# Cached attention: the value matmuls of a slot's second key tile are issued after the third's scores, beside the third's

**Trace summary.** One profiled execution on the slowest core, in us unless ns is written; L12 is line 12 of the kernel. 1 busy time (PEld: TensorE's weight loads), 2 busy tenths in 40 slices (PEclk: granted clock), 3 DMA queues, 4 the chain that ended last, 5 costly groups with the idle time before them and its releaser, 6 DMA issues.

```text
span 432.5 us, 7505 instructions
## 1 busy us (share of the span) xinstructions
PE 392.5 (91%) x2879; PEld 207.7 (48%) x2879; DVE 286.1 (66%) x694; ACT 240.4 (56%) x363; POOL 38.7 (9%) x39
## 2 busy tenths in 40 slices
PE   7987977899998999799988889789999999999896
PEld 3664633436785777556655345123333343332445
DVE  4466645842476564565568386997799999855665
ACT  1426553385234334557666743747666655778655
POOL 3930020000000100010002000120000000010020
PEclk9999999999999999999999999899999999999999
DMA  7800000000000001300100000000000000000001
GB/s 236 364 6 15 2 2 0 0 2 0 2 0 7 10 2 37 98 2 14 38 2 3 21 17 14 2 1 3 23 0 14 12 2 0 2 1 2 1 2 49
DMA packets 9128, 10.87 MB, mean 25 GB/s; under 512 B 3819, under 2 KB 8069, under 8 KB 8709
## 3 DMA queue, kind: packets, MB, share of 16 engines
q1 hardware_dynamic: 9093, 10.39, 7.5%
HBM read 7.45 MB, written 0.52 MB: 18 GB/s over the span
## 4 chain that ended last, share of the span: by engine, by line
PE 68%; DVE 16%; ACT 8%; issue 4%; DMA 2%; SPq 1%; POOL 1%; DVEq 0%; ACTq 0%; POOLq 0%
PE one L579 8%; PE one L814 7%; PE pair L560 6%; DVE Mn L1057 5%; PE one L551 4%; PE one L478 3%; PE pair L828 3%; PE one L828 3%; PE one L885 2%; PE one L483 2%; PE one L549 2%; PE one L794 2%; PE one L494 2%; PE pair L483 2%; PE pair L622 2%
## 5 line engine op out<-in xcount | busy, mean ns | idle before, releaser
L1482 ACT ACTIVATE big<-pair 128x1024 f32<-128x1024 f32 (+1 forms) x80 | 79.0, 1021 | 38.6 <-PE pair L560 38.2
L1057 DVE TENSOR_REDUCE Mn<-one 128x1 f32<-128x512 f32 x128 | 80.5, 684 | 13.4 <-PE one L551 13.3
L551 PE MATMUL one<-kw,qst 128*128 128x512 f16 x128 | 42.8, 386 | 6.6 <-DVE Mn L1057 6.0
L579 PE MATMUL one<-big,vst 128*32 128x512 f32 (+1 forms) x320 | 43.5, 616 | 0.7 <-ACT PT L1465 0.6
L560 PE MATMUL pair<-qst,kw 128*128 128x512 f16 x128 | 37.6, 382 | 0.1
L1721 POOL TENSOR_TENSOR rstd<-veps,neghalf 128x4 f32<-128x4 f32 x12 | 12.6, 1054 | 258.8 <-DVE veps L1011 258.8
L1361 DVE TENSOR_TENSOR big<-one,params 128x512 f32<-128x512 f32 x32 | 21.6, 687 | 19.9 <-PE one L868 19.8
L814 PEld LDWEIGHTS one<-params,big 128*128 128x128 f32 x256 | 30.7, 192 | 4.0 <-issue 3.8
L814 PE MATMUL one<-params,big 128*128 128x128 f32 x256 | 31.0, 275 | 0.0
L1346 DVE TENSOR_TENSOR big<-one,big 128x512 f32<-128x512 f32 x24 | 15.5, 687 | 21.7 <-PE one L847 21.7
L551 PEld LDWEIGHTS one<-kw,qst 128*128 128x128 f16 x128 | 12.4, 97 | 33.1 <-DVE Mn L1057 19.5
(11 more groups left out here) (300 smaller groups left out, 754.4 us busy)
## 6 DMA issues: line engine op xcount, KB each, us to landing
kw<-kst SPq DMA_DIRECT2D x64, 32.0 KB, 1.8
params<-par_dram SPq DMA_DIRECT2D x1, 1408.0 KB, 14.4
params<-par_dram SPq DMA_DIRECT2D x1, 1116.0 KB, 10.0
params<-par_dram SPq DMA_DIRECT2D x1, 1024.0 KB, 11.7
params<-par_dram SPq DMA_DIRECT2D x1, 904.0 KB, 6.6
halves<-half_dram SPq DMA_DIRECT2D x1, 800.0 KB, 8.1
params<-par_dram SPq DMA_DIRECT2D x1, 526.0 KB, 15.2
X<-x_dram SPq DMA_DIRECT2D x2, 256.0 KB, 3.1
```

Of the source, the lines that this page charges most:

```text
L551: pe.matmul(t.ap, q, kw[:, j % KR, g], start=True, stop=True).then_inc(t.filled, 1)
L579: mm = pe.matmul(t.ap[32 * g:32 * g + 32], window(vst[0:nk, b, k], 4 * g + s), big[0:nk, 2 * buf + g % 2], start=first, stop=last)
L1057: v.tensor_reduce(dst, src, AX.X, ALU.max).then_inc(t.drained, 1)
L1482: a.activation(big[0:nk, 2 * buf:2 * buf + 2], t.wide[0:nk], ACT.Exp, scale=SCALE).then_inc(t.drained, 1)
```

**Timings so far.**

| | before |
|---|---|
| time, median of 3 runs | 435.27 us (434.3 to 437.82) |
| profiled execution: its own time, span | 434.28 us, 432.5 us |
| TensorE matmuls busy | 392.5 us (91%) |
| VectorE busy | 286.1 us (66%) |
| ScalarE busy | 240.4 us (56%) |
| value matmuls, L579, 320 instructions | 43.5 us |
| maxima, VectorE L1057, 128 of 512 columns | 80.5 us |
| exponentials, ScalarE L1482, 80 | 79.0 us |

**Reference program.**

```python
def _L1_xattn_ref(x, cache_k, cache_v, cache_len, wq, wk, wv, wo, bo):
    ...
    k = jnp.concatenate([past_k, k_new], axis=1)
    v = jnp.concatenate([past_v, v_new], axis=1)
    ...
    scores = jnp.einsum('bhqd,bhkd->bhqk', qh, kh) / np.sqrt(hd).astype(np.float32)
    ...
    attn = jax.nn.softmax(scores, axis=-1)
    out = jnp.einsum('bhqk,bhkd->bhqd', attn, vh)
    out = out.transpose(0, 2, 1, 3).reshape(B, T, C)
    return out @ wo.T + bo
```

**Patch.**

`PARTS` maps a half to the range of key tiles whose value matmuls follow it; 11 is half 1 of the next slot. Before, tile `k - 1` followed half `2k + 1`: tiles 0, 1, 2, 3, 4 after the halves 3, 5, 7, 9, 11. Now tiles 1 and 2 both follow half 7, and nothing follows half 5. The matmuls, their order among themselves, and the work of the other engines are the same.

```diff
+        PARTS = {3: (0, 1), 7: (1, 3), 9: (3, 4), 11: (4, 5)}
...
+            def sums(j, k0, k1):
+                keys = key_tiles("e")
+                for k in range(k0, k1):
+                    values("e", j, *keys[k][:2], k == 0, k + 1 == len(keys))
...
-                    if gp == 1 and k >= 1:
-                        values("e", j, *keys[k - 1][:2], k == 1, False)
-                    if n == 1 and j >= 1:
-                        values("e", j - 1, *keys[-1][:2], len(keys) == 1, True)
+                    if n in PARTS:
+                        sums(j, *PARTS[n])
+                    if n + 2 * len(keys) in PARTS and j >= 1:
+                        sums(j - 1, *PARTS[n + 2 * len(keys)])
...
-                    values("e", B * SL - 1, *key_tiles("e")[-1][:2], False, True)
+                    for n, part in PARTS.items():
+                        if n >= 2 * len(key_tiles("e")):
+                            sums(B * SL - 1, *part)
```

**Forecast.** It took TensorE and VectorE as the joint limit beside the maxima, ScalarE in slot 7. Slots 2 to 4 (+2.1), 0 and 1 (+0.6) and 7 (+1.0) summed to +3.7, so 439.0 us; it predicted 438.8 us, 435.3 to 441.5.

**Outcome.** Slower: a run takes 0.62% more time than it did.

The kernel became slower: 439.75 us as the median of 20 runs (436.73 to 443.09), beside 436.38 us for 20 runs of the kernel before (433.91 to 439.99). The ratio is 1.0062, with a 95% interval of 1.004 to 1.0083, or 2.7 us more (0.0062 x 436.4); the two medians alone differ by 3.4 us.

A forecast was written before the change was run, and what follows sets the result against it.

The forecast's parts named there:

- What bounds the stage: Where maxima run beside the heads, TensorE (15.98 of slot 2's 16.4 us) and VectorE (15.23) limit together; ScalarE (10.47) has room.
- The first half of the mechanism: In the period losing about 1.0 us of value matmuls, TensorE gains nothing beyond VectorE's pace, since three banks hold its lead.
- The second half: In the period with two value groups, VectorE's at most three queued maxima run out; the narrow tile comes 0.95 us late.
- Slots 0 and 1: The +0.7 us per slot counts by half here, 0.6 us together, because waits for side work may absorb it.
- Slots 5 and 6: Taken as neutral: no time gained or lost in these two slots.
- Slot 7: ScalarE is the limit (14.31 of 16.00 us); with two value groups the next scores come about 1 us late: +1.0.
- The way to the other side: Across the slots, waits elsewhere absorb delays and TensorE saves about 0.2 us in each of eight: 433.7 us; no separate chance.

**Why the prediction was right, and which terms were off.**

The main cause: while TensorE works through two value groups in a row (sixteen value matmuls, those of two key tiles, in 1.92 us), the engine that it feeds runs dry, and that engine is near its own limit. In slots 1 to 4 (a slot is four heads of one batch entry) it is VectorE, which reduces scores to maxima there: it idles 0.78 or 0.79 us once per slot, and a slot takes 0.52 to 0.57 us longer; in slot 7 it is ScalarE with its exponentials, which idles 1.27 us instead of 0.28, and the slot takes 0.86 us longer. With VectorE's maxima cut to half of their columns and slot 7's exponentials to a quarter, slots 2 to 4 take 0.21 or 0.22 us less with the groups paired than with them apart, and slot 7 0.02 less; slot 1 takes 0.12 more. Where the engine that TensorE feeds is not near its limit, the pairing costs next to nothing.

The prediction was 438.8 us with a range of 435.3 to 441.5; the measured median is 439.75 us, and the ratio puts 2.7 us on the kernel before, where the prediction's sum had 3.7. It gave a change within 1% the largest chance, 0.55, and 0.6% was measured. The total alone is a weak test: the range takes in the time of the kernel before, and the sum stood on 435.27 us from 3 runs where 20 runs gave 436.38, so part of the oversized cost was made up by a base that was 1.1 us low. The mechanism is tested by its terms:

- What bounds the stage: it said that TensorE and VectorE are the limit together while maxima run, and that ScalarE has room. With the maxima cut to half of their columns, VectorE's work in slot 2 falls from 15.23 to 10.46 us and the slot only from 16.21 to 15.39 us in the old order: VectorE was a limit, and TensorE stands close behind it.
- The first half of the mechanism: it said that TensorE, freed of a value group, cannot run ahead, since three banks hold what it can compute. In the trace after, TensorE's score tiles for the maxima wait there for VectorE's reductions, twice 0.21 us in slot 2, and VectorE itself runs without a gap.
- The second half: it said that two value groups outlast VectorE's queue and reckoned 0.95 us of idle time. The idle time is 0.78 or 0.79 us, repeated in every slot from 1 to 4. The term was too large: per slot 0.7 us was forecast and 0.57 measured, in the three slots counted fully 2.1 and 1.71. The double group takes 1.85 us on the chain of waits, where twice a single one is 1.98. For this saving of a pair the prediction took 0.1 us in its sum and 0.2 in its rival, and no row before shows either; the runs show 0.13 on the chain, and 0.21 or 0.22 in slots 2 to 4 with the cut maxima.
- Slots 0 and 1: it gave them 0.6 us together (half of twice 0.7 is 0.7), on the ground that side work may absorb half. That the sum came near is luck, as neither slot pays half. Slot 1 absorbs little (0.52), with the same gap of 0.79 us. Slot 0 absorbs all of it: with slots 0 to 4 paired, its first value group to slot 1's takes 22.74 us, without a gap of VectorE behind the double group, and 22.75 before. In these two traces the granted clock is lower in the same stretch (0.72 and 0.75 between 275 and 280 us). In the other traces with the full maxima it fell between 280 and 290 us, and slot 0 took 22.93 us after, and 24.17 with slots 5 to 7 alone paired, where the slow stretch held up a value group; so these two say nothing of the order.
- Slots 5 and 6: taken as neutral; they came to 0.12 and -0.24 us.
- Slot 7: it called ScalarE the limit (busy 14.31 of 16.00 us) and forecast 1.0 us for ScalarE's lost time; 0.86 was measured. TensorE, busy 15.29 us in the same stretch, is nearly as much of a limit: with the exponentials cut to a quarter, slot 7 falls only from 7.01 to 6.77 us. With only the late slots paired, slot 7 pays the same 0.86 us.
- The way to the other side: it said that waits elsewhere absorb the delays and a saving of about 0.2 us per slot comes through, for 433.7 us. The saving exists: 0.21 or 0.22 us in slots 2 to 4 with the cut maxima, and 0.24 in slot 6, where TensorE shows no wait in the trace after. The waits elsewhere did not absorb the delays. With the groups paired in slots 0 to 4 alone the kernel took 438.93 us (ratio 1.0047), and its trace is 2.27 us longer from slot 1's first value group to slot 7's fourth; with them paired in slots 5 to 7 alone it is 0.75 us longer.

One rule could have pointed to the gap. The Trainium skill, on its page "Perfetto Trace Analysis", section "Optimization Strategy", says that the same gap repeating on the engine that should be saturated can mean that there is too little SBUF or PSUM for the next tile. The trace agrees as far as it goes: VectorE's 0.78 us gap repeats in slots 2, 3 and 4 behind a ring of three banks. The kernel before has the same three banks and no such gap, so here the order brought it out, and no run here has a ring of another depth.

**What to carry to other kernels.**

Where the engine that is fed is near its own limit, a burst on the feeding engine should be shorter than the work queued for the fed one: here three banks of maxima cover one value group of 1.0 us and not two, so the even spacing was the better order. Pairing like matmuls did shorten a slot, by 0.21 or 0.22 us in slots 2 to 4 with the cut maxima, but with the full maxima it cost 0.57; judge that stage by stage, since VectorE, at 66% of the span, was the engine that ran dry in one stage, and ScalarE, at 56%, in another. When two traces start from different lags, compare them from one repeated instruction to the next: slots with the same order agreed within 0.02 us across kernels with the same work, while the spans differed by 5.5 us for a change worth 2.7.

**What was not expected of the hardware.**

Most of the lag ahead of the change comes from TensorE's clock. Between 78 and 84 us, on work that is the same in both kernels, the granted clock of the profiled execution after was 0.50, the lower level of 1.2 GHz, and before it was 1.00 (2.4 GHz). The trace after lags by 0.36 us when this stretch begins (a matmul of L549 before at 77.04 us, of L550 after at 77.40) and by 2.65 us behind it (85.45 and 88.10). The first 4 us of it, after and then before, with the granted clock in the third column from the end:

```profile
78.00:82.00 4.00, 4.00 (x20) 3.15 (x19) 1.27 (x3) 0.60 (x1) 0.00 (x0) 0.50 0.00 0
```

```profile
78.00:82.00 4.00, 3.59 (x26) 2.24 (x26) 2.78 (x14) 1.24 (x4) 0.00 (x0) 1.00 0.00 0
```

The stretch ahead of it was thinly filled in both (TensorE busy 2.25 and 2.72 us of 4 in two stretches from 70 to 78 us after, 2.56 and 2.67 before), yet the same instructions ran at the lower level in one execution and not in the other; why the one fell is not shown. A second stretch at the lower level lies around slot 0's first value groups, at a different place in each (0.75 between 275 and 280 us before, 0.72 between 280 and 285 us after). Over the runs the times go with the clock: the executions after range from 436.73 us at a mean granted clock of 0.995 to 443.09 at 0.980.
